# Low parts of the expert weights on VectorE, maxima two tiles earlier, turned-back parts copied by VectorE

## The diff under test

The low parts of the first and second expert weights (four of each) are made by VectorE, one a tile from tile 37 on, with a semaphore of their own that TensorE waits for before the mixture. GpSimd keeps the router's and the output projection's low parts. Tiles 14 and 16 get two products for maxima instead of one, so that each later one comes up to two tiles earlier. The copy of the turned-back parts goes from ScalarE to VectorE for the first seven units, as it already was for the eighth. Three of the router's semaphores become one.

```diff
-    LATE_PARTS = 1 + IC + 2 * KT + MT
+    LATE_PARTS, MIXTURE_PARTS = 1 + IC, 2 * KT + MT
+    mixture_split = sem("mixture_split")
...
-    for n, count in enumerate((3, 3, 2, 0, 1, 1, 2, 1, 1, 1, 1, 1, 1, 2) + (1,) * PER_GROUP * (GROUPS - 2)):
+    for n, count in enumerate((3, 3, 2, 0, 1, 1, 2, 1, 1, 1, 1, 1, 1, 2, 2, 1, 2) + (1,) * (PER_GROUP * (GROUPS - 2) - 5)):
...
     # run_pool, low_parts
-            parts += [(kept.w1_raw, kept.w1_hi, kept.w1_lo, slice(k, k + 1), slice(256 * n, 256 * (n + 1))) for k in range(KT) for n in range(2)]
-            parts += [(kept.w2_raw, kept.w2T_hi, kept.w2T_lo, slice(m, m + 1), slice(0, D)) for m in range(MT)]
...
     # run_act
-        def parts(u):
-            act.wait_ge(turned_back, u + 1)
-            A(att_parts[:, :, u // 2 * 2:u // 2 * 2 + 2, in_queries(u)], of_unit(u).rearrange("p (w c q) -> p w c q", w=2, c=2), ACT.Copy).then_inc(att_split, 1)
...
-            for u in units_at(t, PARTS_AT):
-                parts(u)
...
-        act.wait_ge(margin_set, 1)
+        act.wait_ge(router, 3)
...
     # run_dve
+        def mixture_low():
+
+            parts = [(kept.w1_raw, kept.w1_hi, kept.w1_lo, slice(k, k + 1), slice(256 * n, 256 * (n + 1))) for k in range(KT) for n in range(2)]
+            parts += [(kept.w2_raw, kept.w2T_hi, kept.w2T_lo, slice(m, m + 1), slice(0, D)) for m in range(MT)]
+            for raw, hi, lo, row, at in parts:
+                yield V.tensor_tensor(lo[:, row, at], raw[:, row, at], hi[:, row, at], ALU.subtract).then_inc(mixture_split, 1)
+
+        MIXTURE_FROM = 37
+        mixture_parts = mixture_low()
...
             for u in units_at(t, SHARE_AT):
                 normalize(u)
+            if t >= MIXTURE_FROM:
+                next(mixture_parts, None)
+            for u in units_at(t, PARTS_AT):
+                parts(u)
...
     # run_pe, mixture
             pe.wait_ge(f_split, q + 1)
+            pe.wait_ge(mixture_split, MIXTURE_PARTS)
...
             if t == OUTPUTS_FROM:
-                pe.wait_ge(late_split, 1 + IC)
+                pe.wait_ge(late_split, LATE_PARTS)
...
-        pe.wait_ge(late_split, LATE_PARTS)
```

More of the change, by code:

```diff
@@ L1557, in attention_phase @@
     y_sums, x1_set, f_set, f_hi_set, f_split = sem("y_sums"), sem("x1_set"), sem("f_set"), sem("f_hi_set"), sem("f_split")
-    logit_sums, router, margin_set, tanh_set = sem("logit_sums"), sem("router"), sem("margin_set"), sem("tanh_set")
-    weight_hi_set, weight_split, weight_turned, weightT_set, weight_sums = (
-        sem("weight_hi_set"), sem("weight_split"), sem("weight_turned"), sem("weightT_set"), sem("weight_sums"))
+    logit_sums, router, tanh_set = sem("logit_sums"), sem("router"), sem("tanh_set")
+    weight_split, weight_turned, weightT_set, weight_sums = (
+        sem("weight_split"), sem("weight_turned"), sem("weightT_set"), sem("weight_sums"))
     h_sums, h_set, mixed_set, mixed_hi_set, mixed_split, out_sums, out_set, stored = (
@@ L1891, in run_dve @@
         dve.wait_ge(router, 2)
-        V.tensor_tensor(margin[:, :], top[:, :, 0], top[:, :, 1], ALU.subtract).then_inc(margin_set, 1)
+        V.tensor_tensor(margin[:, :], top[:, :, 0], top[:, :, 1], ALU.subtract).then_inc(router, 1)
         for q in range(QB):
@@ L1895, in run_dve @@
         last.then_inc(router, 1)
-        dve.wait_ge(router, 3)
+        dve.wait_ge(router, 4)
         V.tensor_copy(top_no32[:, :, :], top_no[:, :, 0:2]).then_inc(router, 1)
-        dve.wait_ge(router, 4)
+        dve.wait_ge(router, 5)
         for q in range(QB):
@@ L1902, in run_dve @@
         last.then_inc(router, 1)
-        dve.wait_ge(router, 5)
+        dve.wait_ge(router, 6)
         V.tensor_tensor(lead[:, :, :], first[:, :, :], second[:, :, :], ALU.subtract).then_inc(router, 1)
         V.tensor_tensor(either[:, :, :], first[:, :, :], second[:, :, :], ALU.add).then_inc(router, 1)
-        dve.wait_ge(router, 7)
+        dve.wait_ge(router, 8)
         dve.wait_ge(tanh_set, 1)
-        for to, done in ((weight_split16[:, :, 0:EXPERTS], weight_hi_set), (weight, weight_hi_set)):
+        for to in (weight_split16[:, :, 0:EXPERTS], weight):
             for q in range(QB):
@@ L1911, in run_dve @@
                                               op0=ALU.mult, op1=ALU.add)
-            last.then_inc(done, 1)
-        dve.wait_ge(weight_hi_set, 2)
+            last.then_inc(router, 1)
+        dve.wait_ge(router, 10)
         V.tensor_tensor(weight_split16[:, :, LOW_ROW:LOW_ROW + EXPERTS], weight[:, :, :], weight_split16[:, :, 0:EXPERTS], ALU.subtract
```

## The program it belongs to

```python
h = gru(x, cond)                                  # 1024 steps, in float32
q, k, v = h_pos @ Wq.T, h_pos @ Wk.T, h_tok @ Wv.T    # 16 heads, 4 key/value heads of 64
q = rotate(q, q_phase_angle)
att = q @ k.T / 8 + slopes * (i - j), masked for j > i
x = x + softmax(att) @ v @ Wo.T
f = x + wavelet_gate(x, cond)                     # comes to x times a gate per column
logits = f @ Wg.T + bg; top2 = top_k(logits, 2); gates = softmax(top2)
out = x + sum(gates * (2.0 * (gelu(f @ W1[e].T) @ W2[e].T)))
```

## Where the time went without the edit

| | |
|---|---|
| median of 3 executions | 272.35 us (272.14 to 272.83) |
| the profiled execution | 271.34 us |
| its span, slowest core (core 1) | 269.3 us (cores 265.9 to 269.3) |
| granted TensorE clock, cores 1 and 5 / the others | 0.962 / 0.974 |
| busy: TensorE, VectorE, ScalarE, GpSimd | 225.2, 173.3, 167.6, 108.9 us |
| tiles' low parts of the probabilities on GpSimd | 48, 43.4 us |
| maxima on VectorE | 48, 25.8 us |

### One profiled run, no edit

The page is one execution under the profiler, slowest core; times in us unless marked ns, Lnnn a source line. Parts: engine busy times, 40 slices in busy tenths (PEclk is TensorE's granted clock), DMA queues, the critical chain, the costliest instruction groups (busy, mean ns, idle before and its releaser), DMA issues. The chain is left out here.

```text
span 269.3 us, 7293 instructions; the slowest of 8 cores (265.9 to 269.3 us)
## 1 busy us (share of the span) xinstructions
PE 225.2 (84%) x2891; PEld 162.2 (60%) x2891; DVE 173.3 (64%) x502; ACT 167.6 (62%) x395; POOL 108.9 (40%) x195
## 2 busy tenths in 40 slices
PE   0298999999989999888999873977997968989685
PEld 0046666666657886677677752444664635668675
DVE  4568867785567999977777750587783643530464
ACT  3757676677766676445389312645996965988531
POOL 3161000003430004855455530023789998979200
PEclk9999999999999999999999997797997995999999
DMA  6799300000000000000000000000020000000001
GB/s 129 260 233 292 90 2 0 2 0 2 2 2 0 2 1 2 4 2 2 0 2 2 4 2 10 2 19 19 2 61 0 5 21 0 2 4 0 2 2 39
DMA packets 8316, 8.29 MB, mean 31 GB/s; under 512 B 2454, under 2 KB 6614, under 8 KB 8278
## 3 DMA queue, kind: packets, MB, share of 16 engines
q1 hardware_dynamic: 7440, 6.99, 9.8%
q10 hardware_dynamic: 838, 0.79, 0.9%
HBM read 6.73 MB, written 0.26 MB: 26 GB/s over the span
## 5 line engine op out<-in xcount | busy, mean ns | idle before, releaser
L1696 POOL TENSOR_TENSOR probs_lo<-probs,probs_hi 128x512 f16<-128x512 f32 (+3 forms) x48 | 43.4, 912 | 12.5 <-ACT probs_hi L1751 11.6
L1816 DVE TENSOR_REDUCE peak<-att_bank 128x1 f32<-128x512 f32 (+3 forms) x48 | 25.8, 555 | 23.3 <-PE att_bank L1976 16.8
L1750 ACT ACTIVATE probs<-att_bank 128x512 f32<-128x512 f32 (+3 forms) x48 | 23.8, 497 | 9.1 <-PE att_bank L2007 5.7
L732 ACT ACTIVATE off<-gru_bank 128x128 f16<-128x128 f32 x32 | 8.9, 278 | 24.1 <-PE gru_bank L1420 21.1
L1751 ACT ACTIVATE probs_hi<-att_bank 128x512 f16<-128x512 f32 (+3 forms) x48 | 23.8, 496 | 0.0
L1973 PE MATMUL att_bank<-k_a,q_a 67*128 67x512 f16 (+3 forms) x48 | 16.8, 365 | 3.1 <-DVE peak L1816 1.9
L1182 PE MATMUL gru_bank<-xT_hi,w_hi 128*128 128x512 f16 x24 | 8.6, 520 | 11.9 <-DVE xT_hi L787 11.9
L2004 PE MATMUL att_bank<-q_a,k_a 97*128 97x512 f16 (+3 forms) x48 | 17.2, 358 | 1.6 <-ACT q_a L1728 1.2
L2005 PE MATMUL att_bank<-q_b,k_b 128*128 128x512 f16 (+3 forms) x48 | 17.1, 357 | 0.0
L1031 DVE SCALAR_TENSOR_TENSOR off_rh<-gru_bank,by_r 128x128 f16<-128x128 f32 x32 | 9.3, 290 | 11.8 <-PE gru_bank L1230 11.8
L1254 PE MATMUL gru_bank<-fine_t,w_hi 128*128 128x128 f16 x168 | 13.0, 220 | 2.9 <-DVE fine_t L938 1.5
(11 more groups left out here) (351 smaller groups left out, 766.1 us busy)
## 6 DMA issues: line engine op xcount, KB each, us to landing
xT<-in_xT SPq DMA_DIRECT2D x2, 512.0 KB, 7.3
wo_raw<-in_woT SPq DMA_DIRECT2D x2, 512.0 KB, 9.6
w_raw<-in_W ACTq DMA_DIRECT2D x1, 512.0 KB, 8.7
w_raw<-in_W SPq DMA_DIRECT2D x1, 512.0 KB, 3.4
wq_raw<-in_wqT SPq DMA_DIRECT2D x1, 512.0 KB, 5.8
w_raw<-in_w1T SPq DMA_DIRECT2D x1, 512.0 KB, 7.6
w_raw<-in_w2T SPq DMA_DIRECT2D x1, 512.0 KB, 11.3
k_b<-k_a SPq DMA_DIRECT2D x3, 128.0 KB, 2.4
```

The lines of the kernel that those rows point to most:

```text
L1696: G.tensor_tensor(tile_view(probs_lo[r], t), tile_view(probs[r], t), tile_view(probs_hi[r], t), ALU.subtract).then_inc(probs_split, 1)
L1750: A(tile_view(probs[r], t), tile, ACT.Exp, scale=SCORE_SCALE)
L1816: V.tensor_reduce(peak[:, c, g, qb:qb + 1], m_bank[turns.index(("max", i)) % 2][:, 0:max_width(i)], AX.X, ALU.max).then_inc(peak_done, 1)
```

## Forecast, written ahead of the run

GpSimd was taken to bound the attention tiles at about 200 to 250 us. 4.3 us of waits and 2.1 us of clock made 6.4, less some 2 us: 4.4 us gained, 267.9 us, 8 in 10 between 265.0 and 271.2.

## Measured

The kernel now needs 2.9% less time.

The kernel after the change takes 264.35 us (263.79 to 266.58), that before 272.59 us beside it: ratio 0.971, 95% interval 0.965 to 0.977. The spans of the cores are 260.1 to 262.2 us, and the granted clocks 0.980 and 0.987. In the profiled executions the span of the slowest core fell from 269.3 to 262.2 us and the mean of the eight from 267.5 to 261.2 us.

The account below looks back on a forecast made before the run.

Parts of the forecast that it names:

- GpSimd bounds the tiles around 215 to 225 us: Attention tiles: GpSimd works every microsecond from 215 to 220 us and 4.84 of the next 5, so it bounds them.
- the gain was priced by TensorE's waits for the peaks: Third group's second half: two of TensorE's three waits for peaks, 5.6 us in all, go, giving 4.3 us.
- 2 us are given back, since ScalarE and GpSimd then set the pace: Near the end: some 2 us come off 6.4 us, as ScalarE, busy 3.83 us of five, and GpSimd, 4.72, set the pace.
- the clock comes back, 2.1 us: From 225 to 230 us: if the granted clock, 0.58 before, holds, 0.42 x 5 = 2.1 us come back.
- the first of TensorE's three waits for the peaks: The wait preceding the moved work stays, put at 1.3 us, about half of 5.6 - 2.9 us.
- the stretch behind 250 us is untouched: Tail of the kernel behind 250 us: the change alters nothing there.
- the work on VectorE is off the path: VectorE's added 4.8 us of copies and eight subtractions cost nothing, being beside tiles where it idles.
- The rival by which VectorE's in-order list would starve TensorE at every unit: At seven units, copies awaiting products hold the next maximum and TensorE starves: 273.8 us; slower was given 0.06.

## Afterwards

### Why the prediction was right in its direction and too small in its size

**The main cause.** GpSimd's list set the pace of the middle tiles, and eight low parts of weights, of 0.67 us each, left it. On core 2 GpSimd was busy for 28.0 of the 28.9 us from the start of tile 16 to that of tile 36; after the change it was busy for 22.9 us, and this stretch took 23.8 us. The low parts moved alone brought the kernel from 272.65 to 266.75 us. With the rest of the change and the low parts left on GpSimd it took 268.89 us instead of 264.35. Put back on GpSimd in another place, behind the last peaks, they brought it to 269.91 us. The stretch took 28.9 us before, 24.8 with the low parts moved alone, 28.0 with everything but them, 23.8 with the whole change. The clock does not explain it: with everything but them, a core with a full clock and one with a clock halved for 3.4 us both took 28.0 us. The other two parts of the change add less. From tile 0 to tile 47 of core 2 the low parts alone gave 4.1 us, the maxima ahead alone 1.4 and the copies on VectorE alone 0.6; the three together gave 5.9 us.

**Step: GpSimd bounds the tiles around 215 to 225 us. Right.** It was busy in all of 215 to 220 us and in 4.84 of the next five. It had 6% of the chain that ended last, and it has 1% after.

**Step: the gain was priced by TensorE's waits for the peaks (the scales of the half groups, made by GpSimd), 4.3 us. The failed step, together with the next.** The prediction counted the two later of three waits of TensorE for the peaks and treated the rest of GpSimd's relief as no gain. The named wait was only where the backlog showed. With the maxima two tiles ahead and the low parts left on GpSimd, the wait for peaks fell from 5.6 to 1.1 us and tiles 16 to 36 gave only 0.9 us; TensorE waited for the low parts of the probabilities instead, 2.8 to 4.4 us where it had been 1.5. With the low parts moved alone the waits for peaks kept 3.7 us, and the stretch gave 4.1 us. The right term is the length of what left the list of the engine that sets the pace: 5.4 us as a sum of the eight, 5.1 us of GpSimd's busy time, as the records of neighbouring products overlap a little. Of it 4.1 us came back with the low parts moved alone, 4.2 us were lost when they alone were left on GpSimd, and the stretch gave 5.1 us with all three parts. In the stretches up to the last exponential the forecast had 4.3 less 2 us, without its clock term, and core 2 shows 5.9 us.

**Step: 2 us are given back, since ScalarE and GpSimd then set the pace. Wrong.** The whole 5.1 us that left GpSimd's busy time came back from tile 16 to 36, and 0.7 us more up to tile 47. TensorE's waits for ScalarE's exponentials did rise from 0.3 to 1.4 us on core 2, but no 2 us were missing in the sum. GpSimd remained busy 4.84 us of the five from 225 to 230, but from 195 to 252 us TensorE waited 0.2 us for its low parts and 0.2 us for its peaks; a full busy share did not mean that anybody stood behind it. With the copies left on ScalarE the kernel took 265.43 us, 1.1 us more, so ScalarE did not take the gain back either. The 2 us were read from busy shares near the end, with no wait that stood for them.

**Step: the clock comes back, 2.1 us. Right in kind, too large in size.** The clock from 225 to 230 us on the slowest core went from 0.58 to 1.00. Before, the two slowest cores took 1.5 us longer from tile 16 to 36 than core 2. Their clock was halved for 9.2 us in that stretch, up to 209 us and from 222 to 229 us, and that of core 2 for 3.4 us from 221 us. The earlier dip is not in the forecast: with the low parts moved alone, two cores with such a dip took 25.5 us for the stretch and the others 24.8. That leaves, as an estimate from these runs, about 0.7 us for the longer dip from 222 to 229 us, where the forecast had 2.1. The forecast took every microsecond of TensorE's slower work as time of the kernel, but while GpSimd set the pace TensorE had waits to spare: with everything but the low parts changed, a halved clock for 3.4 us made it busy for 1.3 us more and the stretch no longer. So the sum by stretches on the slowest core is 5.1 us of the list and 1.5 us of clock from tile 16 to 36, 0.7 from tile 36 to 47, 0.2 ahead of tile 16, less 0.2 in the tail, and 0.8 us ahead of the first tile, which is no effect of the change: the start of that tile differs by up to 1.8 us between the cores of the kernel before.

**Step: the first of TensorE's three waits for the peaks, at about 204 us and put at 1.3 us, stays. Wrong, and small.** It was 1.6 us before, and 0.7 us with the copies moved alone; the low parts and the maxima together left 1.1 us of it, and the whole change 0.2 us. Tiles 0 to 16 took 0.3 us less with the copies moved alone, and 0.2 us less with the whole change on the slowest core.

**Step: the stretch behind 250 us is untouched. Right on the slowest core,** where the time behind the last exponential went from 19.0 to 19.2 us. On core 2 it went from 19.9 to 19.5 us, where the clock had been halved for 3.4 us before.

**Step: the work on VectorE is off the path. Right.** TensorE waited 1.0 us for maxima after the change (0.2 before). Each subtraction took VectorE 0.62 to 0.64 us, not half of the 0.69 us of a copy with twice the elements, and TensorE waited for none. The rival by which VectorE's in-order list would starve TensorE at every unit came about at one place only, with 0.8 us: with the copies alone on VectorE the kernel was faster, not slower, 270.59 us against 272.65.

### What to carry to other kernels

When a wait names a small product of an engine that has been busy without a gap, as GpSimd was for 28.0 of 28.9 us here, price the engine's list and not the wait: ask what remains of the time if that one product came at once. The cheap proof is to make only that product early; if the wait moves to the engine's next product, the list is the limit, and what counts is each microsecond taken off it. Deduct a give-back only if a wait in the trace stands for it, since a high busy share of an engine for which nobody waits cost nothing here. Price a halved clock by the pace too: where TensorE waits for another engine, its slower work may only fill the wait.

### What the runs showed of the hardware

VectorE and GpSimd slowed each other when both made subtractions with both inputs in SBUF. VectorE's timeline on core 0 after the change, and then with the low parts moved alone:

```profile
229.82 0.75 DVE L1842 TENSOR_TENSOR w_lo<-w_raw,w_hi 128x256 f16<-128x256 f32 x2
...
232.45 1.58 DVE L1842 TENSOR_TENSOR w_lo<-w_raw,w_hi 128x256 f16<-128x256 f32 x2
233.96 1.46 DVE L1842 TENSOR_TENSOR w2T_lo<-w_raw,w2T_hi 128x256 f16<-128x256 f32 x2
```

```profile
235.73 2.19 DVE L1848 TENSOR_TENSOR w2T_lo<-w_raw,w2T_hi 128x256 f16<-128x256 f32 x2
...
238.39 2.13 DVE L1848 TENSOR_TENSOR w2T_lo<-w_raw,w2T_hi 128x256 f16<-128x256 f32 x2
```

A subtraction of this size took VectorE 0.42 us when it was alone (the low part of the last unit). These took 0.62 to 0.64 us on average, and in the second fence 2.19 and 2.13 us for two. GpSimd's timeline in the same stretch, after the change on core 0, and four such products and a low part of a unit before it on core 2:

```profile
234.28 0.85 POOL L1665 TENSOR_TENSOR att_lo<-att,att_hi 128x256 f16<-128x256 f32 x1
235.10 5.09 POOL L1695 TENSOR_TENSOR probs_lo<-probs,probs_hi 128x512 f16<-128x512 f32 x4
```

```profile
238.97 4.51 POOL L1696 TENSOR_TENSOR probs_lo<-probs,probs_hi 128x512 f16<-128x512 f32 x4 [0.26 <-ACT probs_hi L1751]
243.44 0.67 POOL L1664 TENSOR_TENSOR att_lo<-att,att_hi 128x256 f16<-128x256 f32 x1
```

Four such products of 512 columns took 5.09 us beside VectorE's subtractions and 4.51 us without, and the low part of a unit 0.85 instead of 0.67 us. The maxima and copies, which VectorE reads from PSUM, show no such effect: with the maxima alone moved, GpSimd's 512 columns took 1.15 us beside a maximum of 0.69 us, and after the change its 256 columns took 0.68 us beside a copy.

The Trainium skill says in its page "SBUF — State Buffer", section "Who interferes with whom", that VectorE and GpSimd share a pair of ports as an exclusive lock, and its page "GPSIMD Engine Reference", section "Specifications", names VectorE's instructions with two SBUF inputs among those that contend. By that rule the trace agrees: only the subtractions with both inputs in SBUF met it, and on core 0 it cost VectorE about 1.7 us in all and GpSimd about 1.4 us, both estimates from the products' times beside and without it. Tiles 36 to 47 took 12.8 us on core 2 with these subtractions on VectorE and 12.8 us with them ahead on GpSimd, so it cost the kernel nothing there. No run here separates waiting for a lock from a shared rate.
